# Gated cross-attention with a routed feed-forward block: eleven first loads as four, stacking two groups ahead, split weighing, GpSimd's splits around the routing

### What does this kernel compute?

```python
x = x + jnp.tanh(g_xattn[0]) * xattn(layernorm(x), ctx)      # x, ctx: (32, 64 channels, 256)
x = x + jnp.tanh(g_ffn[0]) * ffn(layernorm(x))
# xattn: 1x1 projections q, k, v with biases; 8 heads of 8 channels; rotary embedding on q and k;
scores = jnp.einsum('bhtc,bhsc->bhts', q, k) / math.sqrt(8)
p = softmax(scores); out = jnp.einsum('bhts,bhsc->bhtc', p, v)   # then the projection Wo, bo
# ffn: 8 experts of 176 units, the best 2 of each row by x @ Wg.T, softmax over those two
for e in range(8):
    h = silu(x @ W1[e].T) * (x @ W2[e].T)
    y = y + w[..., e:e+1] * (h @ W3[e].T)
```

### What was edited?

- SP: x and context come interleaved in one array, so each pair is one load; all projection weights are one load; rotary tables, biases, identity, numbers, output projection and gates are one table. Eleven loads become four. The selection tile isn't loaded: ACT writes it from the identity in three instructions (`select`).
- Start: pair 1's `norm_x` goes from DVE to POOL, POOL turns pair 1 in two halves (keys, then queries), one clear of `kM` goes to POOL and one behind the first statistics on DVE. `project_v` of both pairs and the stacking of group 1 come ahead of the first score. Group 0's keys are written by ACT and DVE, two heads each, and group 1's are moved by DMA as those of the later groups.
- Loop: stacking is two groups ahead (`stack(n + 2)` in iteration n); `add_max(n)` stands in iteration n, between the two halves of `weigh(n - 2)`, where it was `add_max(n - 1)` at the head. `score(n + 1, 1)` moves to the end of iteration n.
- End of attention: the last two `score_t` stand between up-projections, `exp_gate(0)` ahead of the last `expo`.
- POOL: all up pieces are split in one run; of the down pieces one is rounded ahead of the second normalisation's root, its rest waits for `normalise(2, 2)`, the others for `normalise(3, 2)`, which on DVE stands behind `route(0)` and `glu_u(0)`.

```diff
-            sp.dma_start(xt[:, 0, :], x_d[0]).then_inc(x_in[0], 16)
-            sp.dma_start(ct[:, 0, :], c_d[0]).then_inc(c_in[0], 16)
-            sp.dma_start(wp[:, 0:2, :], w_proj[:, 0:2, :]).then_inc(wp_in[0], 16)
...
+            sp.dma_start(xc[:, 0].rearrange("p i t -> p (i t)"), xc_d[0]).then_inc(x_in[0], 16)
+            sp.dma_start(wp[:], w_proj).then_inc(wp_in, 16)
+            sp.dma_start(tab[:], table).then_inc(tab_in, 16)
+            sp.dma_start(xc[:, 1].rearrange("p i t -> p (i t)"), xc_d[1]).then_inc(x_in[1], 16)
...
+            mask_k(1)
             mask_k(2)
             mask_k(3)
+            load_up(RAW)
             mask_k(4)
-            load_up(RAW)
+            load_up(RAW + 1)
             mask_k(5)
-            load_up(RAW + 1)
+            load_up(RAW + 2)
+            load_up(RAW + 3)
             mask_k(6)
-            load_up(RAW + 2)
             mask_k(7)
...
             pe.wait_ge(zeros_ready, 1)
             warm(WARM_START)
-            pe.wait_ge(wp_in[0], 16)
+            pe.wait_ge(wp_in, 16)
             project_k(0, st_bank[0])
-            warm(WARM_Q)
...
+            for j in range(GH):
+                ones(0, (k_zeroed, 1), j)
+            ones(1, (k_zeroed, 2), 0)
+            ones(1, (k_zeroed, 2), 1)
+            select(0, slice(0, 3, 2))
+            select(1, slice(0, 4, 3))
+            select(2, slice(1, 3))
...
             mask_k(0, 0)
             mask_k(0, 1)
             copy_q(0)
-            mask_k(0, 2)
-            mask_k(0, 3)
+            copy_kq(1)
             copy_rope(0)
...
+            for j in range(GH):
+                ones(2, (k_zeroed2, 1), j)
             copy_rope(1)
+            copy_kq(2)
+            copy_qm(0)
             for n in range(1, GROUPS - 1):
                 expo(n - 1, 0)
                 expo(n - 1, 1)
+                if n + 2 < GROUPS:
+                    copy_kq(n + 2)
                 expo(n - 1, 2)
+                copy_qm(n)
+                expo(n - 1, 3)
...
+            round_down(0)
             inverse_root(0, ln2, root2, mv2, veps2, rstd2)
-            for i in range(6, UP_LOADS):
-                round_up(i)
-                split_up(i)
-            for i in (0, 1, 2):
-                split_down(i)
+            pool.wait_ge(norm_steps, 4 * HALF + 3)
+            split_down(0)
+            pool.wait_ge(norm_steps, 4 * (HALF + 1) + 3)
+            round_down(1)
+            split_down(1)
             inverse_root(1, ln2, root2, mv2, veps2, rstd2)
```

More of the change, by code:

```diff
@@ L378, in score_t @@
                     pe.wait_ge(rope_copied, 4)
+                if n == 0 and h == 1:
+                    pe.wait_ge(gates_ready, 1)
                 if 4 * n + h >= 2:
@@ L479, in _ @@
             project_k(1, aux)
+            project_v(0)
             stack_k(0)
+            project_v(1)
             stack_q(0)
[L482 to L483 removed]
+            pe.wait_ge(rope[0], 5)
+            for b in range(2):
+                mm = pe.matmul(st_bank[1][b * C:(b + 1) * C, 0:1], wo[:, 0:C], wo[:, C:C + 1], start=True, stop=True)
+            mm.then_inc(bv_projected, 1)
+            stack_k(1)
+            stack_q(1)
             score(0, 0)
             score(0, 1)
+            score(0, 2)
+            score(0, 3)
             for r in range(2):
                 project_q(1, st_bank[0], r)
[L488 to L498 removed]
+            stack_k(2)
+            stack_q(2)
             score(1, 0)
+            add_max(0)
+            score(1, 1)
             last = GROUPS - 1
             for n in range(1, last):
[L504 to L509 removed]
                 score_t(n - 1, 0)
+                if n + 2 <= last:
+                    stack_k(n + 2)
+                    stack_q(n + 2)
                 score(n, 2)
@@ L513, in _ @@
                 score(n, 3)
+                score_t(n - 1, 2)
                 if n >= 2:
-                    weigh(n - 2, 0)
-                score_t(n - 1, 2)
+                    weigh(n - 2, (0,))
+                add_max(n)
                 score(n + 1, 0)
+                if n >= 2:
+                    weigh(n - 2, (1,))
                 score_t(n - 1, 3)
-            add_max(last - 1)
-            score(last, 1)
-            weigh(last - 3, 1)
-            project_out(0)
+                score(n + 1, 1)
+                if n == last - 1:
+                    project_out(0)
             score_t(last - 1, 0)
@@ L905, in _ @@
                 row_max(n, 1)
+                if n <= 2:
+                    copy_v(n - 1)
                 row_max(n, 2)
```

319 lines of the change are left out of this document (125 added, 194 removed).

### What does the profiler show before the change?

One profiled execution on the slowest core, in us unless ns is written; L12 is line 12 of the kernel. 1 busy time (PEld: TensorE's weight loads), 2 busy tenths in 40 slices (PEclk: granted clock), 3 DMA queues, 4 the chain that ended last, 5 costly groups with the idle time before them and its releaser, 6 DMA issues.

```text
span 91.3 us, 1636 instructions; the slowest of 8 cores (88.0 to 91.3 us)
## 1 busy us (share of the span) xinstructions
PE 78.8 (86%) x535; PEld 61.3 (67%) x535; DVE 63.0 (69%) x142; ACT 43.8 (48%) x91; POOL 46.0 (50%) x52
## 2 busy tenths in 40 slices
PE   4749968996999998999898999915999999999970
PEld 1136657974857674767555658805499999999960
DVE  5856955397566559754979775999985787749430
ACT  6794191588667674858455673300204431134300
POOL 7932560099999992939201999998049000000000
PEclk9995695699999999999999999995559999999999
DMA  1989980000110034333439414500000000001001
GB/s 50 132 258 241 298 283 23 0 0 11 32 27 24 22 72 136 80 121 58 155 59 322 115 27 144 152 0 0 0 0 0 0 7 0 0 0 57 0 0 57
DMA packets 4471, 6.76 MB, mean 74 GB/s; under 512 B 944, under 2 KB 2672, under 8 KB 4464
## 3 DMA queue, kind: packets, MB, share of 16 engines
q1 hardware_dynamic: 4464, 6.67, 26.4%
HBM read 5.82 MB, written 0.26 MB: 67 GB/s over the span
## 4 chain that ended last, share of the span: by engine, by line
PE 66%; DVE 14%; DMA 12%; issue 2%; ACT 2%; SPq 1%; DVEq 0%
PE s_bank L419 10%; PE s_bank L360 9%; DMA kM<-kqS 7%; PE st_bank L382 7%; PE stk_bank L419 6%; PE pv_bank L396 6%; PE st_bank L300 5%; DMA wp<-in_w_proj_dram 5%; PE pv_bank L466 4%; PE aux L466 4%; PE st_bank L456 3%; DVE oh L838 3%; DVE mpl L769 2%; ACT kqS L594 2%; PE stk_bank L345 2%
## 5 line engine op out<-in xcount | busy, mean ns | idle before, releaser
L769 DVE TENSOR_REDUCE mpl<-s_bank 128x2 fp32r<-128x512 f32 x32 | 21.3, 685 | 9.8 <-PE s_bank L360 9.7
L613 ACT ACTIVATE probs<-st_bank 128x512 f32<-128x512 f32 x32 | 18.3, 597 | 10.7 <-PE st_bank L382 10.2
L360 PE MATMUL s_bank<-kM,kqS 128*128 128x256 f32 x64 | 13.9, 305 | 1.9 <-DMA kM<-kqS 1.0
L382 PE MATMUL st_bank<-qM,kM 128*128 128x256 f32 x64 | 14.6, 310 | 0.4 <-ACT qM L607 0.4
L382 PEld LDWEIGHTS st_bank<-qM,kM 128*128 128x128 f32 x64 | 9.7, 188 | 6.7 <-issue 3.9
L1009 POOL TENSOR_TENSOR wup_lo<-w_raw,wup_hi 128x704 fp32r<-128x704 f32 (+1 forms) x8 | 13.7, 1714 | 0.7
L360 PEld LDWEIGHTS s_bank<-kM,kqS 128*128 128x128 f32 x64 | 9.8, 194 | 3.3 <-DMA kM<-kqS 1.9
L396 PE MATMUL pv_bank<-probs,vE 128*32 128x256 f32 x128 | 10.0, 390 | 0.0
L1005 POOL TENSOR_SCALAR wup_hi<-w_raw 128x704 fp32r<-128x704 f32 (+1 forms) x8 | 6.3, 789 | 3.2 <-DMA w_raw<-in_w_up_dram 3.1
L638 ACT ACTIVATE hT_hi<-st_bank 128x512 fp32r<-128x512 f32 (+1 forms) x6 | 3.4, 563 | 8.7 <-PE st_bank L456 8.7
L419 PE MATMUL s_bank<-wup_hi,xT_hi 128*128 128x352 f32 (+1 forms) x16 | 4.9, 391 | 2.9 <-DVE rot_b L845 2.9
(11 more groups left out here) (134 smaller groups left out, 179.8 us busy)
## 6 DMA issues: line engine op xcount, KB each, us to landing
w_raw<-in_w_up_dram SPq DMA_DIRECT2D x6, 352.0 KB, 3.6
w_raw<-in_w_down_dram SPq DMA_DIRECT2D x4, 352.0 KB, 3.7
w_raw<-in_w_up_dram SPq DMA_DIRECT2D x2, 356.0 KB, 6.1
kM<-kqS SPq DMA_DIRECT2D x24, 24.0 KB
cst<-in_table_c_dram SPq DMA_DIRECT2D x1, 324.0 KB, 5.1
tab<-in_table_a_dram SPq DMA_DIRECT2D x1, 258.5 KB, 4.3
xt<-in_x_dram SPq DMA_DIRECT2D x2, 128.0 KB, 3.6
ct<-in_ctx_dram SPq DMA_DIRECT2D x2, 128.0 KB, 3.5
```

The source lines that it names most:

```text
L360: mm = pe.matmul(s_bank[h % 2][:, t * T:(t + 1) * T], kqS[:, n % 2, 0, t * P:(t + 1) * P], kM[:, n % KBUF, h, :], start=True, stop=True)
L382: mm = pe.matmul(st_bank[h % 2][:, s * T:(s + 1) * T], kM[:, n % KBUF, h, s * P:(s + 1) * P], qM[:, n % 2, :], start=True, stop=True)
L613: nc.scalar.activation(probs[:, n % 2, h, :, :].rearrange("p s t -> p (s t)"), st_bank[h % 2][:], ACT.Exp, scale=SCALE).then_inc(exp_done, 1)
L769: nc.vector.tensor_reduce(mpl[:, n % 2, :, Q * h + MROW:Q * h + MROW + 1].rearrange("p t o -> p (t o)"), s_bank[h % 2][:].rearrange("p (t ...
```

### How long did it take before?

| | us |
|---|---|
| median of 3 runs (range) | 93.4 (92.96 to 94.38) |
| profiled execution | 93.41 |
| span of its slowest core (6) | 91.3 |
| spans of the eight cores | 88.0 to 91.3 |
| busy: PE / DVE / ACT / POOL | 78.8 / 63.0 / 43.8 / 46.0 |
| PE's and key moves' share of the chain that ended last | 66% / 7% |

### What was expected?

Bounds: a serial start, a nearly full TensorE in the attention loop, then DVE's routing with TensorE idle. 93.4 less 2.1 (start), 2.4 (loop) and 5.0 (routing) makes 83.9 us; range 81.5 to 88.0.

### What happened to the run time?

Run time went down by 6.9%.

The changed kernel takes 86.47 us (median of 10 runs, 86.17 to 86.91) where the kernel before takes 93.18 in the same comparison (92.28 to 94.38): ratio 0.9309, 95% interval 0.9272 to 0.9346. So it is faster by 6.7 us. Forecast were 83.9, a gain of 9.5; the measured time lies inside the range, 2.6 above the forecast. The profiled execution took 86.24, with core 2 the slowest.

A forecast was written before the change was run, and what follows sets the result against it.

The forecast's parts named there:

- Routing and feed-forward: Gate matmul to second transposition: shorter index conversion and one-hot rows, no TensorE stall; gain 5.0 us, bounds 3.5 and 5.5.
- The second routing: Second pair's routing beside POOL's moved splits: may stretch by up to 1 us, costed at nothing because up-projections cover it.
- The start: Kernel start to copy_qm(0): from 19.8 to 17.7 us, gain 2.1, bounds 3.3 and 0.5.
- 0.3 later: First score matmul at 12.7 us, because project_v stands ahead of the first stacking and group 1's stacking ahead of the scores.
- The 17.7: Time of copy_qm(0): first score at 12.7 plus 5.0 us of ACT's serial work and hops.
- lower bound of 0.5: Smallest gain at the start, if weights land late or the second query projection runs at half clock again.
- ACT's serial work takes 5.0: First score to copy_qm(0): 4.4 us of ACT's copies and fills, with 0.1 for each of six hops.
- Rival 1: Clock falls after an idle stretch at the loop's end on one core, slowing up-projections some 3 us: 86.9; chance 0.18.
- The loop: copy_qm(0) to first gate matmul: TensorE work 28.4 plus waits, together 32.4 for 34.8; gain 2.4, bounds 0 and 3.8.
- 0.4 for transfers behind two weight loads in a row: Attention loop: TensorE wait for key transfers queued behind two weight loads, 0.4 us of the 32.4.
- rival 2: Loop gains nothing: waits go from transfers to DVE's maxima; time 86.3, chance 0.10.
- Rivals 3 and 4: 3: DVE's chain late through a POOL subtraction, 86.4, chance 0.08; 4: key transfers each 2 us late, 97.9, chance 0.03.

The follow-up runs named there:

- in_routing: Changed kernel with POOL's w_down rounding and subtractions waiting for the first gate scores instead of the normalisations; 88.45 us, ratio 0.945 to the kernel before.
- no_hold: Changed kernel with POOL's two waits for the normalisations ahead of the w_down splits taken out; 89.51 us, no ratio.
- clear_later: Changed kernel with POOL's clear of vE waiting until the first normalised x is written; 85.55 us, ratio 0.920 to the kernel before.
- one_ahead: Changed kernel with stacking in the loop back to one group ahead, from iteration 2 on; 99.12 us, ratio 1.059 to the kernel before.
- together: Changed kernel with the two halves of each weighing together again, ahead of add_max; 84.80 us, ratio 0.907 to the kernel before.
- warm10: Changed kernel with ten warm-up matmuls for seven; 85.92 us, ratio 0.918 to the kernel before.
- root_first: Changed kernel with ten warm-ups, vE's clear behind the normalised x, second normalisation's first-pair root ahead of the first w_down rounding; 85.96 us, ratio 0.920 to before.
- combo2: Changed kernel with weighing halves together, ten warm-ups, vE's clear behind the normalised x, earlier rotation of second pair's keys; 84.82 us, ratio 0.904 to before.

### Why was the prediction right and wrong?

**Routing and feed-forward: right in size and place.** Forecast 10.0 us from gate to second transposition and a gain of 5.0; measured 9.9 and 5.1. Conversion and one-hot rows, the stall for rot_b and the full clock came as written. in_routing shows the cause by bringing it back. Of the reason given ("POOL now finishes all up-weights in the loop and stops before the routing") the first half carries it by no_hold; the stop protects the normalisation ahead of it. The second routing, costed at nothing, has one longer instruction on core 2 (the difference of the two best scores, 0.42 for 0.16, beside POOL's last subtraction), and the rest of the span is unchanged.

**The start: the step that failed.** "One is moved behind the statistics and one goes to POOL, so it waits no longer": of three clears ahead of the normalised x I followed the two that moved to DVE's and POOL's queues, and not POOL's clear of `vE`, which the change puts directly beside the normalisation. It takes 1.86 for 0.41 there, shown by clear_later, and on core 2 it costs the query projection 0.50. The second part, "0.3 later", counted on fast projections: on core 2 they run at half rate, and the two `project_v` take 1.06 and 1.01 us for 0.61 each, so the first score is 2.1 late. This is what the step left out: the slowest of eight cores counts, and it is one whose start ran slowly. The 17.7 itself is the mean of the five other profiles with this start, though the clear was missed, so there it is right in part by luck. The lower bound of 0.5 is met in number and not for its reason: the weights did not land late (the key projection starts at 5.43, where the first piece landed at 5.78 before), and the second query projection took 1.02, which is full rate. The step that ACT's serial work takes 5.0 from the first score to `copy_qm(0)` was good: 4.5. Rival 1 had the clock fall in the loop's end; in this profile it was half rate in the start that cost.

**The loop: a smaller gain, and not out of TensorE's waits.** Forecast 2.4; measured 1.7 to the gate's matmuls, where the forecast cut, 1.4 to the gate's scores, and 1.3 there in the mean of the cores (36.1 to 34.8). The term that was too small is the work: by busy time TensorE works 30.0 of the 33.1 us and waits 3.1, where the sum has 28.4 and 4.0. From start to start of its rows, waits taken off, the seven additions of the maxima take 2.15 for the 1.2 counted, 0.31 each for 0.17: that row was read behind a stacking, and five now stand behind a half weighing. Scores and transposed scores, slow steps included, take 16.5 for 16.1, the other terms come within 0.1. Of the waits, "0.4 for transfers behind two weight loads in a row" was nearly met, 0.48 on core 2, though group 6's transfer takes 3.36, for 1.92 to 2.65 on the chain before, and stands on the chain against the sign that none would for over 1 us. The maxima took 0.4 of their 1.6 (0.17 and 0.21), so rival 2, no gain, had little of its reason.

Against the kernel before, the waits changed places. In the mean of the cores, from `copy_qm(0)` to the gate's scores, TensorE waits 2.8 us before and 2.9 after: for key transfers 1.1 and then 0.65, as written, for maxima 1.1 and then 0.25, but for copies of the query tile 0.4 and then 1.3, and 0.66 for a copy of stacked keys is new. What falls is its busy time, 32.2 to 30.0 (cores 6 and 2, to the gate's matmuls). Two pairs of transposed scores that moved behind the gate are about 0.5 of that; what the rest is stays open. one_ahead shows that the new order needs the distance of two: without it the transfers cost TensorE 7.5 us of waits. That the weighing apart "removes none of this work" was right; together shows that it costs 1.4 of the loop, more than the whole miss.

**Rivals 3 and 4** did not occur in the changed kernel; in_routing brings rival 3 about: 2.0 us more by the medians, 1.3 by the ratios, for its 2.5.

**Where a gain at the start goes.** Beside the one profile of the changed kernel, clear_later and warm10 seem to bring `copy_qm(0)` 1 to 2 us forward on most cores, while 0.5 to 0.9 arrives. Most of that gap is this profile's late start: against the 17.7 of the five others, clear_later's mean is 17.6 and warm10's 17.3. The spans of all executions agree, 83.3 in the mean of the cores for the changed kernel, 82.8 and 82.9 for these two. The slowest of eight cores counts, and in clear_later, root_first and combo2 two or three of them run the second query projection at half clock. POOL's rotation takes no more than 0.17 of a gain; the wait for key transfers grows by 0.2 in warm10's mean and not in clear_later's.

### What carries over to other kernels?

When an instruction moves to another engine's queue, list what then runs beside each instruction of DVE, clears included: here a neighbour on POOL held up a normalisation, an index conversion and one-element operations until it ended, and left others alone (a rotary product kept 0.48 beside a clear). A delay of 1.3 us ahead of a full TensorE stretch went with 3.2 us of loop in no_hold (core 0), where the granted clock fell to 0.57 behind it, so a wait is priced with what runs behind it. Splitting the weighing to fill waits did not pay: the unsplit order was faster by 1.7 us. And a forecast for the slowest of eight cores needs the spread over several executions, not one profile.

### What was not expected of the hardware?

- A GpSimd clear, which reads nothing, stretched a DVE normalisation from 0.41 to 1.86 us on all eight cores. By the rule of the Trainium skill on the page "SBUF — State Buffer" (section "SBUF: two separate sides"), cited above, any GpSimd instruction, so a clear too, can keep the pair from DVE in its two-port modes; the 1.86 and clear_later's 0.41 agree.
- The records grant a clock of 1.00 for the first 12 us on core 2, while four projection matmuls take 2.08 there, and 1.13 to 1.27 with three more warm-ups; core 3 of the kernel before, whose clock reads 1.000 throughout, has 2.07 too. The Trainium skill warns, on the page "TensorE: Matmul & The Clock Gate" (section "Part 1: The HAM clock gate (the "warmup" mystery)"), that the clock's trace events on trn2 have been seen to be unreliable; these rows agree, so early rates are read from the durations.
- A key transfer took 1.92 to 1.99 us on one_ahead's chain, where the last load had been issued some 4 us before or earlier, and 3.36 (changed) and 4.52 (together) where two weight loads had been issued within the last 1.4 us.
